# A graph-attention loop whose query-key products and sums are made for four work items in one instruction instead of two

## What was changed

`multiply` and `add_up` now take a step of four items (1024 elements in each partition) in one instruction each, where there were two of each (512 elements). The keys get four PSUM banks, two for each step's parity; the sums of values get two banks instead of three. VectorE's order within a step was: multiply, add, add_up, add, multiply, add, add_up, add; it is now: multiply, add, add, add_up, add, add.

```diff
 spread_keys(q), on TensorE
-                if q >= 3:
-                    pe.wait_ge(prod_made, q - 2)
+                if q >= 4 and q % 2 == 0:
+                    pe.wait_ge(prod_made, s - 1)
                 for n in range(2):
-                    mm = pe.matmul(ps[:, q % 3, n * D:(n + 1) * D], maskT[:, s % 2 * QUAD + q % 2 * 2 + n, :],
+                    mm = pe.matmul(ps[:, s % 2 * 2 + q % 2, n * D:(n + 1) * D], maskT[:, s % 2 * QUAD + q % 2 * 2 + n, :],
...
 sum_values(i), on TensorE
-                if i >= 3:
-                    pe.wait_ge(v_added, i - 2)
-                pe.matmul(ps[:, 3 + i % 3, 0:D + H], mask[:, i // GRP % 2, i % GRP, :],
+                if i >= 2:
+                    pe.wait_ge(v_added, i - 1)
+                pe.matmul(ps[:, 4 + i % 2, 0:D + H], mask[:, i // GRP % 2, i % GRP, :],
...
-                    pe.wait_ge(scored, (b + 1) * BLK // 2)
+                    pe.wait_ge(scored, (b + 1) * QPB)
...
-            def multiply(q):
-
-                i = 2 * q
+            def multiply(s):
+
+                i = QUAD * s
                 v.wait_ge(got[i % SLOTS // QUAD], 16 * QUAD * (i // SLOTS + 1))
-                v.wait_ge(k_spread, q + 1)
-                if q >= 2:
-                    v.wait_ge(scored, q - 1)
-                v.tensor_tensor(prod[:, q % 2, :].rearrange("p (a b) -> p a b", a=2),
-                                ps[:, q % 3, :].rearrange("p (a b) -> p a b", a=2),
-                                slots[:, i % SLOTS:i % SLOTS + 2, D:], ALU.mult).then_inc(prod_made, 1)
+                v.wait_ge(k_spread, 2 * s + 2)
+                if s >= 1:
+                    v.wait_ge(scored, s)
+                v.tensor_tensor(prod.rearrange("p c (a b) -> p c a b", a=2),
+                                ps[:, s % 2 * 2:s % 2 * 2 + 2, :].rearrange("p c (a b) -> p c a b", a=2),
+                                slots[:, i % SLOTS:i % SLOTS + QUAD, D:].rearrange("p (c a) b -> p c a b", a=2),
+                                ALU.mult).then_inc(prod_made, 1)
...
-                v.tensor_reduce(score[:, b % 2, at:at + 2, :].rearrange("p w h -> p (w h)"),
-                                prod[:, q % 2, :].rearrange("p (g d) -> p g d", d=HD), X_AXIS,
+                v.tensor_reduce(score[:, b % 2, at:at + QUAD, :].rearrange("p w h -> p (w h)"),
+                                prod.rearrange("p c (g d) -> p (c g) d", d=HD), X_AXIS,
                                 ALU.add).then_inc(scored, 1)
...
-                v.tensor_tensor(into, into, ps[:, 3 + i % 3, 0:D + H], ALU.add).then_inc(v_added, 1)
+                v.tensor_tensor(into, into, ps[:, 4 + i % 2, 0:D + H], ALU.add).then_inc(v_added, 1)
...
 the step, on VectorE
                 if s < NQ:
-                    multiply(2 * s)
+                    multiply(s)
                 if past >= 0:
                     add_values(past * QUAD)
-                if s < NQ:
-                    add_up(2 * s)
                 if ends_a_block:
                     block_maxima(b)
                 if past >= 0:
                     add_values(past * QUAD + 1)
                 if s < NQ:
-                    multiply(2 * s + 1)
+                    add_up(s)
                 if past >= 0:
                     add_values(past * QUAD + 2)
-                if s < NQ:
-                    add_up(2 * s + 1)
                 if ends_a_block and b > 0:
                     block_factor(b)
                 if past >= 0:
```

More of the change, by code:

```diff
@@ L1534, in make_src_hot, with add_up @@
                                 ALU.is_equal).then_inc(src_hot, 1)
-            def multiply(q):
-                i = 2 * q
+            def multiply(s):
+                i = QUAD * s
                 v.wait_ge(got[i % SLOTS // QUAD], 16 * QUAD * (i // SLOTS + 1))
-                v.wait_ge(k_spread, q + 1)
-                if q >= 2:
-                    v.wait_ge(scored, q - 1)
-                v.tensor_tensor(prod[:, q % 2, :].rearrange("p (a b) -> p a b", a=2),
-                                ps[:, q % 3, :].rearrange("p (a b) -> p a b", a=2),
-                                slots[:, i % SLOTS:i % SLOTS + 2, D:], ALU.mult).then_inc(prod_made, 1)
-            def add_up(q):
-                v.wait_ge(prod_made, q + 1)
-                b, at = 2 * q // BLK, 2 * q % BLK
+                v.wait_ge(k_spread, 2 * s + 2)
[5 more added lines that the diff above has]
+                                ALU.mult).then_inc(prod_made, 1)
+            def add_up(s):
+                v.wait_ge(prod_made, s + 1)
+                b, at = QUAD * s // BLK, QUAD * s % BLK
                 if at == 0 and b >= 2:
                     v.wait_ge(score_turned, b - 1)
-                v.tensor_reduce(score[:, b % 2, at:at + 2, :].rearrange("p w h -> p (w h)"),
-                                prod[:, q % 2, :].rearrange("p (g d) -> p g d", d=HD), X_AXIS,
+                v.tensor_reduce(score[:, b % 2, at:at + QUAD, :].rearrange("p w h -> p (w h)"),
+                                prod.rearrange("p c (g d) -> p (c g) d", d=HD), X_AXIS,
                                 ALU.add).then_inc(scored, 1)
```

## The computation

```python
q = (feat @ Wq.T + bq).reshape(n, H, D)
k = (feat @ Wk.T + bk).reshape(n, H, D)
v = (feat @ Wv.T + bv).reshape(n, H, D)
e = jnp.einsum('ehd,ehd->eh', q[src], k[dst]) * scale
m = jax.ops.segment_max(e, dst, num_segments=n)
ex = jnp.exp(e - m[dst])
denom = jax.ops.segment_sum(ex, dst, num_segments=n)
sa = ex / denom[dst]
agg = jax.ops.segment_sum(sa[:, :, None] * v[src], dst, num_segments=n)
```

## Baseline

| what | value |
|---|---|
| median of 3 runs | 2023.42 us (2023.06 to 2025.19) |
| the profiled execution | 2024.03 us, its span 2022.5 us |
| VectorE (DVE) busy, whole span | 1295.8 us, 64% |
| TensorE (PE) busy, whole span | 1486.6 us, 74% |
| ScalarE (ACT) busy, whole span | 795.3 us, 39% |
| GpSimd (POOL) busy, whole span | 537.6 us, 27% |
| PSUM banks of keys / of sums of values | 3 / 3 |

### One profiled run, no edit

The page is one execution under the profiler, slowest core; times in us unless marked ns, Lnnn a source line. Parts: engine busy times, 40 slices in busy tenths (PEclk is TensorE's granted clock), DMA queues, the critical chain, the costliest instruction groups (busy, mean ns, idle before and its releaser), DMA issues.

```text
span 2022.5 us, 26623 instructions
## 1 busy us (share of the span) xinstructions
PE 1486.6 (74%) x6327; PEld 1102.1 (54%) x6327; DVE 1295.8 (64%) x3141; ACT 795.3 (39%) x2714; POOL 537.6 (27%) x582
## 2 busy tenths in 40 slices
PE   5854556579999999577777787877504307999998
PEld 3632222257777777345555555555203205788887
DVE  7567999973443443479999999999678208211111
ACT  1222777720110110037766677776657306300000
POOL 0000000000000000377777777775005362100000
PEclk9666988989999999769999989999756758999999
DMA  4001343435676675488777777777330210899884
GB/s 166 0 8 50 163 195 163 185 139 197 234 279 236 231 277 216 129 256 248 243 239 239 236 231 239 242 239 218 119 66 33 57 49 0 162 172 168 162 162 81
DMA packets 201572, 340.19 MB, mean 168 GB/s; under 512 B 33489, under 2 KB 137179, under 8 KB 195291
## 3 DMA queue, kind: packets, MB, share of 16 engines
q1 hardware_dynamic: 165739, 225.23, 37.4%
q0 software_dynamic: 35712, 113.55, 18.5%
HBM read 236.31 MB, written 99.66 MB: 166 GB/s over the span
## 4 chain that ended last, share of the span: by engine, by line
PE 47%; DVE 29%; issue 14%; ACT 4%; DVEq 3%; POOL 2%; DMA 1%; ACTq 1%; SPq 0%; POOLq 0%
PE ps L1144 13%; PE ps L1036 12%; PE ps L1072 5%; DVE mask L1380 4%; DVE acc L1567 4%; DVE pairs L1392 4%; DVE maskT L1392 4%; PE ps L1083 3%; PE ps L1015 3%; PE ps L1019 2%; DVE maskT L1522 2%; ACT arena L829 2%; DVE pairs L1543 1%; PE ps L912 1%; POOL arena L679 1%
## 5 line engine op out<-in xcount | busy, mean ns | idle before, releaser
L679 POOL DMA_INDIRECT arena<-vq_table,srcT x416 | 417.6, 1004 | 170.3 <-issue 91.8
L829 ACT ACTIVATE arena<-arena 128x64 f32<-128x64 f32 x1664 | 398.5, 334 | 0.4
L1072 PE MATMUL ps<-aux,maskT 128*128 x832 | 245.4, 422 | 53.9 <-DVE maskT L1522 47.4
L1083 PE MATMUL ps<-arena,mask 128*128 128x260 f32 x832 | 258.0, 426 | 30.9 <-DVE acc L1567 17.5
L1144 PE MATMUL ps<-acc,arena 128*128 128x257 f32 x1250 | 271.1, 380 | 0.5 <-DVEq L1778 0.5
L1036 PE MATMUL ps<-acc,arena 128*128 128x256 f32 x1150 | 259.7, 379 | 0.0
L1144 PEld LDWEIGHTS ps<-acc,arena 128*128 128x128 f32 x1250 | 237.4, 190 | 34.2 <-DVEq L1778 0.9
L1036 PEld LDWEIGHTS ps<-acc,arena 128*128 128x128 f32 x1150 | 216.7, 190 | 48.5 <-issue 22.5
L1072 PEld LDWEIGHTS ps<-aux,maskT 128*128 128x128 f32 x832 | 162.7, 207 | 118.9 <-issue 97.9
L1083 PEld LDWEIGHTS ps<-arena,mask 128*128 128x128 f32 x832 | 163.8, 209 | 85.9 <-ACT arena L829 41.6
L668 POOL COPY arena<-stage_xT 128x256 f32<-128x256 f32 x26 | 10.4, 400 | 650.3 <-ACT stage_xT L795 649.1
(11 more groups left out here) (334 smaller groups left out, 2116.3 us busy)
## 6 DMA issues: line engine op xcount, KB each, us to landing
arena<-counts SPq DMA_DIRECT2D x96, 400.0 KB, 7.1
counts_t<-aux SPq DMA_DIRECT2D x23, 1600.0 KB, 5.2
arena<-counts_t SPq DMA_DIRECT2D x23, 1600.0 KB, 7.4
pairs<-dst_rows SPq DMA_DIRECT2D x104, 256.0 KB, 4.7
counts<-mask SPq DMA_DIRECT2D x50, 400.0 KB, 5.0
counts<-maskT SPq DMA_DIRECT2D x25, 400.0 KB, 5.2
counts<-pairs SPq DMA_DIRECT2D x25, 400.0 KB, 5.3
vq_table<-arena SPq DMA_DIRECT2D x26, 256.0 KB, 2.0
```

Source lines behind the costliest of these rows:

```text
L679: pool.indirect_dma_start(out=slots[:, i % SLOTS, :], out_offset=None, in_=vq_table, in_offset=bass.IndirectOffsetOnAxis(ap=srcT[:, i:i + ...
L829: ins = nc.scalar.mul(rows, rows, slots[:, i % SLOTS, D + h:D + h + 1])
L1072: mm = pe.matmul(ps[:, q % 3, n * D:(n + 1) * D], maskT[:, s % 2 * QUAD + q % 2 * 2 + n, :], aux[:, bass.ds(tiles[q % 4 * 2 + n], 1), :].r ...
L1083: pe.matmul(ps[:, 3 + i % 3, 0:D + H], mask[:, i // GRP % 2, i % GRP, :], slots[:, i % SLOTS, 0:D + H], start=True, stop=True).then_inc(v_ ...
```

## Measured

The edit cost 2.5% of the run time.

The changed kernel takes 2074.49 us (median of 4 runs, 2072.58 to 2075.48), against 2023.47 us before (4 runs, 2023.06 to 2025.19): 1.0246 times as long, 95% interval 1.0233 to 1.0259. The profiled execution took 2072.58 us, its span is 2071.0 us.

What follows compares the result with a forecast made beforehand. VectorE was taken to bound the kernel where the change acts; 84 steps losing 0.60 less 0.12 us each make 40 us, block-end steps even, banks nothing, giving 2064 us, range 2046 to 2077 us.

Steps and rivals of the forecast that it cites:

- VectorE bounds the loop, so the sum goes by VectorE's starts: Where the change acts: VectorE busy 96.42 of 100 us, TensorE 79.30; times summed from one VectorE instruction's start to the next.
- A pair of neighbouring adds costs 0.30 us, 84 steps have two: VectorE's steps not ending a block: second add starts after 0.63 us instead of 0.33, costing 0.60 us a step.
- Two instructions of 512 elements become one of 1024, 0.06 us less for each, 0.12 us a step: VectorE's products and, by assumption, sums: two starts of 0.60 us become one of 1.14 us.
- The sum of 40 us: Net loss in the loop: 84 steps lose 0.60 less 0.12, so 0.48 us each.
- I count them as even: The 11 or 12 steps ending a block: their own work still parts the adds, so no net gain or loss.
- nothing for the two banks: PSUM banks for sums: waiting for the add two before leaves TensorE over half a microsecond, so no cost counted.
- The strongest way to the other side: In the loop, neighbouring adds follow at 0.33 us; 0.12 us of about 95 steps stay, ending at 2012 us.

## Afterwards

### Why the prediction was right, and where it fell short

The main cause of the outcome: in VectorE's new order two pairs of accumulating adds stand side by side in each ordinary step, each add waits for the one before it, and the second of a pair starts 0.63 us behind the first instead of 0.33. With this order alone, in the old kernel with its small instructions and three banks, the time went from 2023.91 to 2076.44 us; with the changed kernel's adds made independent of their neighbours it fell from 2074.49 to 2022.11 us, some 8 us of this because VectorE's one-hot mask for the keys no longer met GpSimd's gathers.

- **VectorE bounds the loop, so the sum goes by VectorE's starts.** Right. The other engines had slack and kept it: in a like stretch of 100 us TensorE was busy 79.30 us before and 78.51 us after, and ScalarE's and GpSimd's busy time fell.
- **A pair of neighbouring adds costs 0.30 us, 84 steps have two.** Right. Nearly all of the 168 pairs of the changed loop lie inside the counted stretch, with a median of 0.63 us from start to start. Parting half of them gave back 24.1 us, where 84 times 0.30 is 25.2; by its trace 22 us of that are the adds themselves, while shorter masks (8 us) and longer waits, at block ends above all (9 to 10 us), nearly cancel. The number was taken from the old kernel's own loop end, where adds already stood side by side: the same pair of instructions, elsewhere in the trace, is the best price for a new order.
- **Two instructions of 512 elements become one of 1024, 0.06 us less for each, 0.12 us a step.** Right. From the start of the multiply, and of the reduction, to the next start it is 1.13 us, where two smaller ones took 0.60 us each. With the adds independent, a step without the mask for sums fell from 4.12 to 4.00 us.
- **The sum of 40 us.** Too small: 51 us in the medians. The net of 0.48 us in an ordinary step, times the 82 steps that can be measured, is 39.4 us; they grew by 45.5. Two terms were put at nothing, the mask and the block ends with their two banks. The measured time is 10 us above the forecast and lies in the range of 2046 to 2077 us only by its width, as no part of the range stood for these two.
- **Term left out: the mask of `make_dst_hot`, the one-hot matrix that VectorE builds for the next spread of keys.** The prediction took all other VectorE instructions as unchanged. This one went from 49.9 to 59.0 us in all, 9.1 us, of which some 2.5 us in the block-end steps (0.62 instead of 0.40 us to the next start, eleven times). It now meets GpSimd's gathers at a bad moment in 41 of 104 cases. Without gathers in the loop 2 were left, and the step without the mask for sums was 0.21 us shorter.
- **"I count them as even" for the steps that end a block, and nothing for the two banks.** This is the step that failed. The 11 block-end steps grew by 6.6 us. By their starts, 2.5 us of this are the mask. Another 3.0 us are the wait for the rescaling factor, which TensorE makes at a block's end and VectorE awaits before it scales the accumulator (3.8 us in all before, 6.9 after). And 1.8 us come from the second pair of adds, which the block's own work does not part enough: a single instruction of 0.22 us stands between them, and the second still starts 0.63 us behind the first. The larger instructions give back about 1.4 us; small shifts make up the rest. The wait for the factor is the price of the banks. With two banks the fourth sum of the step waits for an add that stands behind `block_maxima`, VectorE's long chain for the block's maxima; before, it waited for the add ahead of `block_maxima`, and the sum and the spread behind it ran while VectorE made the maxima. Two banks alone, in the old kernel, cost 16.6 us (2040.46 against 2023.91), of which 6.6 us at block ends and 7.0 us in the steps right behind them. In the changed kernel the steps behind grew by 5.7 us, hardly more than the 5.3 us that the adds and the larger instructions account for; why the banks cost nothing more there was not tested. The prediction had looked at the banks in ordinary steps only, where they do hold.
- **The strongest way to the other side, 2012 us if neighbours follow at 0.33 us.** That is the kernel with independent adds, and it took 2022.11 us: the 12 us of the larger instructions are mostly used up, in its trace by the block ends (3.9 us more than in the old kernel) and the steps right behind them (4.3 us more).

The parts of the profiled loop add up: 45.5 (ordinary steps), 6.6 (block ends), 0.1 (first nine) and 1.7 us (behind the last mask) are the 53.9 us by which the last add came later. The stages behind took 5.4 us less in this trace, which no part of the change explains.

### What to carry to other kernels

A chain of dependent instructions on one engine is free as long as a long enough independent instruction stands between any two of them: here a multiply or a reduction of 0.6 us hid the whole 0.30 us, an instruction of 0.22 us hid nothing. Merging or regrouping those instructions takes the cover away, so count the covers that a step needs before merging. Price the new neighbourhood by a place in the trace where the same two instructions already stand side by side. A buffer that is deep enough in the ordinary step has to be checked again in the rare long one, where a consumer stands behind a long serial part.

### What the runs showed of the hardware

**A dependent neighbour on VectorE.** An instruction with an independent one behind it gives way before it ends (an add lasts 0.41 us, the next starts after 0.33). With a dependent one behind it, the next starts after its end: 0.04 us after for two scans of a block's end (start to start 0.46 us, duration 0.42), but 0.21 us after for two adds. The adds' operand address comes from a register, and the trace has a register instruction of 57 ns ahead of each; whether that makes up the rest of the 0.21 us was not tried. The run with independent adds took away the shared data and the wait for the add just before together, so it does not part these two. The Trainium skill, VectorE: DVE Perf Modes, section "The DRAIN you can't avoid", tells of a chain of eight copies that took the same time with a semaphore after each as with one after the last, so that "the semaphore costs nothing extra here". Here, where each add needs the result of the one before it, the second of two neighbours starts 0.63 us behind the first with the dependence and 0.33 us without, in the same order of instructions; for this case the measurement decides.

**A short window in each gather.** In all four traces compared (before, changed, order alone, half parted) the mask of `make_dst_hot` is stretched when it starts about 0.48 to 0.68 us behind the start of a gather instruction, and then it ends about 1.19 us behind that start; one mask of the kernel before, started at 0.57 us, is the exception and lasted 0.48 us. The timeline of the changed kernel, GpSimd and VectorE:

```profile
1106.40 0.95 POOL L679 DMA_INDIRECT arena<-vq_table,srcT  x1 [0.30 <-issue]
1106.90 0.69 DVE L1522 TENSOR_SCALAR maskT<-pairs,lane_p 128x512 f32<-128x512 f32 x1
...
1111.39 0.94 POOL L679 DMA_INDIRECT arena<-vq_table,srcT  x1 [0.30 <-issue]
1111.70 0.48 DVE L1522 TENSOR_SCALAR maskT<-pairs,lane_p 128x512 f32<-128x512 f32 x1
1112.10 1.22 DVE L1532 TENSOR_TENSOR mask<-iota_d,dstl 128x1024 f32<-128x1024 f32 x1
1112.64 1.49 POOL L679 DMA_INDIRECT arena<-vq_table,srcT  x1 [0.30 <-PE ps L1083]
```

Started 0.50 us behind the gather, the mask ends at 1107.59; started 0.31 us behind it, it lasts 0.48 us. The last two lines show the other direction, a gather of 1.49 us under a VectorE instruction of 1.22 us. Gathers recur about every 1.25 us and VectorE's step is fixed, so a change of order shifts the two against each other: 3 masks of 104 lasted 0.60 us or longer before, 41 after, 3 in the run with every second pair of adds parted. The Trainium skill, SBUF — State Buffer, section "SBUF: two separate sides", says that GpSimd instructions and some of VectorE's (those in a 2-port perf mode or, against a GpSimd instruction that reads SBUF, with two SBUF inputs) share a pair of ports under an exclusive lock, held for the whole instruction by whoever starts first. No trace shows in which mode the mask runs. That they hold each other up agrees with the run without gathers; that a gather holds the ports for all of its 0.95 us does not agree with the masks that start 0.3 us into one and lose nothing.

**TensorE's clock behind an idle stretch.** After 3.04 us without work at a block's end the granted clock was 0.50 in one block and 1.00 in another, and the same spread of keys took 1.91 us and 1.03 us. The eleven block-end steps are uneven (10.41 to 12.05 us) where they were 10.46 to 10.88 us before, and the wait for the rescaling factor in them is the longer the lower the granted clock. No run held the clock fixed, so how much of this the clock makes is not isolated.
